# A fused attention and channel-mix kernel: v before k in the opening, low parts moved between VectorE and GpSimd, a doubling of k issued earlier

**Profiler page.** The page is one execution under the profiler, slowest core; times in us unless marked ns, Lnnn a source line. Parts: engine busy times, 40 slices in busy tenths (PEclk is TensorE's granted clock), DMA queues, the critical chain, the costliest instruction groups (busy, mean ns, idle before and its releaser), DMA issues.

```text
span 382.6 us, 6233 instructions; the slowest of 8 cores (379.6 to 382.6 us)
## 1 busy us (share of the span) xinstructions
PE 370.9 (97%) x1974; PEld 316.9 (83%) x1974; DVE 278.4 (73%) x686; ACT 234.9 (61%) x563; POOL 157.7 (41%) x219
## 2 busy tenths in 40 slices
PE   6899999999999999999999999999999999999996
PEld 4577888998989988888889988877887778888885
DVE  4587868877887779556397778776877988589514
ACT  4344458888888886565478887984756334733410
POOL 1341324365446543413215654774643666151000
PEclk9899999999999999999999999999999999999999
DMA  7954534446554555233325455465075111002002
GB/s 168 332 133 108 132 90 111 108 100 180 167 146 109 159 166 164 55 86 84 83 70 131 116 154 179 105 173 178 27 205 183 34 50 27 2 0 82 29 0 110
DMA packets 29423, 43.40 MB, mean 113 GB/s; under 512 B 4176, under 2 KB 10576, under 8 KB 29392
## 3 DMA queue, kind: packets, MB, share of 16 engines
q1 hardware_dynamic: 29392, 43.01, 41.0%
HBM read 20.98 MB, written 5.24 MB: 69 GB/s over the span
## 4 chain that ended last, share of the span: by engine, by line
PE 83%; DVE 5%; DMA 4%; POOL 4%; ACT 1%; issue 1%; SPq 1%; DVEq 0%; POOLq 0%
PE job L580 22%; PE score L675 9%; PE out L649 8%; PE tr L626 8%; PE job L594 8%; PE out L675 8%; PE job L667 6%; PE score L612 5%; PE score L615 5%; DMA first_stage<-wv 2%; PE out L594 2%; DMA heads_raw<-heads 2%; DVE mixed L1048 1%; POOL probs L1183 1%; POOL wo_second_parts L1164 1%
## 5 line engine op out<-in xcount | busy, mean ns | idle before, releaser
L1183 POOL TENSOR_SCALAR probs<-probs,inv_sums 128x256 f32<-128x256 f32 (+1 forms) x128 | 67.8, 543 | 120.6 <-DVE inv_sums L980 120.6
L808 ACT ACTIVATE probs<-probs,neg_max 128x256 f32<-128x256 f32 (+1 forms) x128 | 70.8, 558 | 17.1 <-DVE neg_max L973 16.8
L986 DVE TENSOR_TENSOR pT<-tr,pT 128x512 fp32r<-128x512 f32 (+1 forms) x96 | 53.1, 594 | 9.6 <-ACT pT L820 8.2
L973 DVE CUSTOM_DVE_ANT_0 probs<-score,band 128x256 f32<-128x256 f32 (+1 forms) x128 | 57.1, 482 | 3.6 <-PE score L615 2.6
L580 PE MATMUL job<-ctxT,wqk 128*128 128x512 f32 x192 | 54.5, 421 | 1.7 <-ACT ctxT L794 0.7
L820 ACT ACTIVATE pT<-tr 128x512 fp32r<-128x512 f32 (+1 forms) x96 | 45.1, 520 | 15.1 <-PE tr L626 14.8
L580 PE MATMUL job<-xT,wqk 128*128 128x512 f32 x180 | 47.2, 399 | 0.0
L626 PE MATMUL tr<-ident,probs 128*128 128x128 f32 x320 | 43.4, 273 | 0.7 <-POOL probs L1183 0.7
L580 PEld LDWEIGHTS job<-ctxT,wqk 128*128 128x128 f32 x192 | 35.2, 196 | 9.6 <-ACT ctxT L794 1.2
L649 PE MATMUL out<-pT,v 128*128 128x256 f32 (+3 forms) x256 | 42.4, 308 | 0.0
L626 PEld LDWEIGHTS tr<-ident,probs 128*128 128x128 f32 x320 | 36.8, 141 | 3.8 <-issue 1.1
(11 more groups left out here) (135 smaller groups left out, 626.3 us busy)
## 6 DMA issues: line engine op xcount, KB each, us to landing
k_twice<-k_hi SPq DMA_DIRECT2D x64, 128.0 KB, 3.1
q_stack<-q_parts SPq DMA_DIRECT2D x64, 128.0 KB, 2.3
heads<-out_sb SPq DMA_DIRECT2D x12, 256.0 KB, 3.5
heads_raw<-heads SPq DMA_DIRECT2D x8, 384.0 KB, 4.2
ring<-wk SPq DMA_DIRECT2D x9, 256.0 KB, 3.4
ring<-wq SPq DMA_DIRECT2D x9, 256.0 KB, 3.0
x<-x SPq DMA_DIRECT2D x8, 256.0 KB, 8.2
ring<-wo SPq DMA_DIRECT2D x8, 256.0 KB, 3.3
```

Of the source, the lines that this page charges most:

```text
L808: act.activation(probs[:, h, score_span(i)], probs[:, h, score_span(i)], ACT.Exp, bias=neg_max[:, c:c + 1], scale=-1.0, accum_out=sums[:, ...
L973: nc.vector.tensor_tensor_reduce(out=probs[:, h, score_span(i)], in0=score_ps[h][:, 0:n], in1=band[:, at_key:at_key + n], scale=-(HEAD ** ...
L986: dve.tensor_tensor(pT[:, h, LO, first:first + n, :], tr_ps[h][:, 0:n * P].rearrange("p (n m) -> p n m", m=P), pT[:, h, HI, first:first + ...
L1183: pool.tensor_scalar(probs[:, h, score_span(i)], probs[:, h, score_span(i)], inv_sums[:, c:c + 1], 1.0, ALU.mult, ALU.mult).then_inc(norme ...
```

**Timings so far.**

- device time, median of 3 (lowest to highest): 384.35 us (383.43 to 385.92)
- profiled execution, its device time: 384.62 us
- its span (slowest core 2; cores 379.6 to 382.6): 382.6 us
- TensorE busy: 370.9 us, 97%
- VectorE busy: 278.4 us, 73%
- ScalarE busy: 234.9 us, 61%
- GpSimd busy: 157.7 us, 41%
- DMA: 43.40 MB, mean 113 GB/s

**Computes.**

```python
# x, ctx: (16, 512, 512), float32; 16 heads of 64; window 128
q = layernorm(x) @ Wq; k = ctx @ Wk; v = ctx @ Wv          # (512, 1024) a batch
s = where(abs(i - j) > 128, -inf, q @ k.T / 8)             # a head at a time
x = x + tanh(g0) * ((softmax(s) @ v) @ Wo)
h = layernorm(x); prev = h shifted by one row
xr, xk = mu_r * h + (1 - mu_r) * prev, mu_k * h + (1 - mu_k) * prev
x = x + tanh(g1) * sigmoid(xr @ Wr.T) * (relu(xk @ Wk2.T) ** 2 @ Wv2.T)
```

**Change tried.** In the opening, the chunks come as ctx, v, ctx, v, and so on, with the first k's weights ninth; the four v tiles of the first batch are multiplied side by side in four banks as chunks arrive, then k, the transposes of x, the second k and q. Fewer chunks' low parts go to VectorE (7 instead of 10 in the opening), more to GpSimd. The jobs of the opening use all eight banks, and the second k's high part has a buffer of its own. In the tail, the low parts of o 4 and of the kept heads of the second tile go from GpSimd to VectorE, the last doubling of k is issued ahead of the loads and the store that stood before it, the split of o 5 moves a step later, heads (1, 0) are split in one place again, and GpSimd takes two chunks of the mix ahead of its shifts.

```diff
 def startup():
-    out = [split("ctx", 0, 0), split("k", 0)] + [split("ctx", 0, d) for d in range(1, DT)]
-    out += [split("v", 0, d) for d in range(DT)]
-    out += [job("k", 0), ("stats", 0, 0), job("v", 0, 0, 0), ("stats", 0, 1), ("apply", 0, 0), split("q", 0),
-            job("v", 0, 0, 1), ("apply", 0, 1), ("stats", 0, 2), ("stats", 0, 3), split("k", 1),
-            job("x", 0, 0), job("v", 0, 0, 2), ("apply", 0, 2), ("apply", 0, 3), split("ctx", 1, 0), job("x", 0, 1),
-            job("v", 0, 0, 3), job("x", 0, 2), job("x", 0, 3), split("ctx", 1, 1), job("k", 1),
-            split("ctx", 1, 2), job("q", 0), split("ctx", 1, 3), ("stats", 1, 0), split("q", 1), ("stats", 1, 1),
+    out = [split(name, 0, d) for d in range(DT) for name in ("ctx", "v")] + [split("k", 0)]
+    out += [("stats", 0, 0), ("stats", 0, 1), ("apply", 0, 0), ("stats", 0, 2), job("v", 0, 0, 0), ("apply", 0, 1),
+            split("k", 1), ("stats", 0, 3), ("apply", 0, 2), job("v", 0, 0, 1), ("apply", 0, 3),
+            job("v", 0, 0, 2), job("v", 0, 0, 3), split("q", 0), job("k", 0), split("ctx", 1, 0), job("x", 0, 0), job("x", 0, 1),
+            split("ctx", 1, 1), job("x", 0, 2), job("x", 0, 3), split("ctx", 1, 2), job("k", 1),
+            job("q", 0), split("ctx", 1, 3), ("stats", 1, 0), split("q", 1), ("stats", 1, 1),
...
         if s == LAST - 1:
-                    + [turn[2], ("heads", 0, 1), ("proj", 0, 0, 0), score[2]] + late + [value[0], score[3], value[1]])
+                    + [turn[2], ("heads", 0, 1), ("proj", 0, 0, 0), score[2], value[0], score[3], value[1]])
     if s == LAST:
-        return ([turn[0], score[0]] + early[0:1] + late[0:1]
+        return ([turn[0], score[0], split(*SPLITS[LAST - 1][1])] + early[0:1] + late[0:1]
...
-BY_VECTOR = [c for n, c in enumerate(CHUNKS[:15]) if n not in (6, 8, 9, 10, 12)]
+BY_VECTOR = [c for n, c in enumerate(CHUNKS[:15]) if n not in (5, 7, 8, 9, 10, 11, 12, 13)]
-BY_VECTOR += [("o", 6)]
+BY_VECTOR += [("o", 4), ("o", 6)]
...
-BANK_OF = [n % 4 if n < START_JOBS else n % 2 for n in range(len(JOBS))]
+JOB0, JOB1, OUT0, OUT1, SCORE0, SCORE1, TR0, TR1 = range(8)
+START_BANKS = [JOB0, JOB1, OUT0, OUT1, SCORE0, TR0, TR1, SCORE1] + [n % 4 for n in range(START_JOBS - 8)]
+BANK_OF = [START_BANKS[n] if n < START_JOBS else n % 2 for n in range(len(JOBS))]
...
+        second_k_hi = at("second_k_hi", X1 + 8 * KB, [P, N], F32R)
...
             load_x(1)
+            for c in range(FIRST_STAGE + RING, IN_START - 1):
+                load_chunk(c)
             double_k(0)
+            load_chunk(IN_START - 1)
...
-            for c in range(FIRST_STAGE + RING, IN_START):
-                load_chunk(c)
+            double_k(1)
             stack_q(0)
-            double_k(1)
             stack_q(1)
...
                 if s == LAST - 1:
+                    for c in loads.get(s, []):
+                        load_chunk(c)
                     load_heads(0, 2)
+                    store_heads(s - 2)
...
-                if s <= LAST:
+                if s == LAST - 2:
+                    pass
+                elif s <= LAST:
                     for c in loads.get(s + 1, []):
                         load_chunk(c)
                     if s - 1 in SPILLED:
                         store_heads(s - 1)
...
+            def project_v_first():
+                tiles = range(TILES)
+                for d in range(DT):
+                    for at_once in ([tiles] if d < DT - 1 else [[t] for t in tiles]):
+                        for a, c in ((HI, HI), (LO, HI), (HI, LO)):
+                            if (a, c) == (HI, HI):
+                                pe.wait_ge(split_hi, CHUNKS.index(("v", 0, d)) + 1)
+                            else:
+                                pe.wait_ge(*split_done(("ctx", 0, d) if a == LO else ("v", 0, d)))
+                            for t in at_once:
+                                last = pe.matmul(job_bank(("v", 0, 0, t))[:, :], ctxT[0][:, a, d, t * P:(t + 1) * P],
+                                                 wv_p[:, c, d, :], start=d == 0 and (a, c) == (HI, HI),
+                                                 stop=d == DT - 1 and (a, c) == (HI, LO))
+                        if d == DT - 1:
+                            last.then_inc(job_full, 1)
...
             def project_out(b, t, half=None):
                 if half in (None, 0):
                     pe.wait_ge(heads_lo, n + 1)
+                    if n == 1:
+                        pe.wait_ge(second_kept_lo, 1)
...
# ScalarE and VectorE, heads (1, 0)
-                    if tuple(what) == (LAST, 0):
-                        heads_hi_far(1, 0)
                     lower_half(*what)
-                elif kind == "heads" and tuple(what) == (1, 0):
-                    heads_hi_kept(1, 0)
...
-                elif kind == "values" and tuple(what) == (LAST, 0):
-                    heads_lo_far(1, 0)
-                elif kind == "heads" and tuple(what) == (1, 0):
-                    heads_lo_kept(1, 0)
...
# VectorE
+                if (kind, *what) == ("scores", LAST - 1, 2):
+                    chunk_lo(("o", 4))
+                elif (kind, *what) == ("values", LAST - 2, 1):
+                    second_tile_kept_lo()
...
# GpSimd
                 if (kind, *what) == ("scores", LAST - 1, 2):
-                    heads_lo_part(0, 1)
-                    chunk_lo(("o", 4))
+                    heads_lo_far(0, 1).then_inc(heads_lo, 1)
+            pool.wait_ge(xn_ready, TILES)
+            chunk_lo(("mr", 1))
+            chunk_lo(AFTER_STEPS[0])
             pool.wait_ge(small_done, 3)
             for m in range(TILES):
                 shift(0, m)
-            chunk_lo(("mr", 1))
-            for chunk in AFTER_STEPS[:2]:
-                chunk_lo(chunk)
+            chunk_lo(AFTER_STEPS[1])
```

More of the change, by code:

```diff
@@ L344, in program @@
         heads_hi, proj_full, x1_ready = sem("heads_hi"), sem("proj_full"), sem("x1_ready")
-        heads_lo = sem("heads_lo")
+        heads_lo, second_kept_lo = sem("heads_lo"), sem("second_kept_lo")
         ln_step2, rstd_ready2, xn_ready = sem("ln_step2"), sem("rstd_ready2"), sem("xn_ready")
@@ L384, in job_bank @@
         def job_bank(what):
-            return (job_ps + out_ps)[BANK_OF[JOBS.index(what)]]
+            return (job_ps + out_ps + score_ps + tr_ps)[BANK_OF[JOBS.index(what)]]
         def job_parts(what):
@@ L395, in job_parts, with k_hi_of @@
                 return [v[b][:, t, :, a, :] for a in (HI, LO)], job_bank(what)[:, :].rearrange("p (h d) -> p h d", h=VH)
-            dst = [q_parts[:, a, :] for a in (HI, LO)] if what[0] == "q" else [k_hi[:, :], None]
+            dst = [q_parts[:, a, :] for a in (HI, LO)] if what[0] == "q" else [k_hi_of(what[1])[:, :], None]
             return dst, job_bank(what)[:, :]
+        def k_hi_of(s):
+            return second_k_hi if s == 1 else k_hi
         def of_head(h):
@@ L458, in double_k @@
                         sp.dma_start(k_twice[to * HEAD:(to + 1) * HEAD, s % 2, h, :].bitcast(F32),
-                                     k_hi[h * HEAD:(h + 1) * HEAD, :].bitcast(F32)).then_inc(k_doubled, 16)
+                                     k_hi_of(s)[h * HEAD:(h + 1) * HEAD, :].bitcast(F32)).then_inc(k_doubled, 16)
             def load_heads(b, t):
@@ L564, in project_qk @@
                 src = xT[b] if name == "q" else ctxT[b]
-                first = name == "k" and s == 0
                 if half != 1:
                     bank_free(what)
-                    if not first:
-                        pe.wait_ge(*split_done(weights_for(name, s)))
+                    pe.wait_ge(*split_done(weights_for(name, s)))
                     if name == "q":
@@ L575, in project_qk @@
                     d, a, c = order[n]
[L576 to L579, removed]
                     last = pe.matmul(bank[:, :], wqk[:, pair % 2, "qk".index(name), a, d, :], src[:, c, d, :],
@@ L600, in scores @@
                     pe.wait_ge(other_rows_zero, 2)
+                    pe.wait_ge(job_done, job_value(("k", 1)))
                 if i == 0:
@@ L623, in turn_probs @@
                         pe.wait_ge(tr_done, m - 1)
+                    else:
+                        pe.wait_ge(job_done, START_JOBS)
                     pe.wait_ge(normed, 8 * s + 2 * q + h + 1)
@@ L728, in _ @@
                         turn_x(which)
+                    elif which == ("v", 0, 0, 0):
+                        project_v_first()
+                    elif which[:3] == ("v", 0, 0):
+                        pass
                     elif which[0] == "v":
@@ L798, in job_hi_part @@
                 act.wait_ge(job_full, job_value(what))
-                if what[0] in "qk" and what[1] > 0:
+                if what[0] in "qk" and what[1] > 0 and what != ("k", 1):
                     act.wait_ge(q_stacked if what[0] == "q" else k_doubled, 64 * what[1])
@@ L826, in lower_half, with heads_hi_part @@
```

(37 more changed lines are left out.)

**Predicted.** TensorE, busy 179.97 of the 180 us from 60 to 240, was taken to set the time, so opening gains reach the end almost whole. 384.35 - 4.1 (opening) - 0.4 (tail) = 379.8 us, range 377.7 to 382.3.

**Outcome.** The kernel now needs 0.56% less time.

| | before | after |
|---|---|---|
| device time, median, 8 runs each, side by side | 383.38 us | 381.55 us (381.27 to 382.37) |
| ratio to before, 95% interval | | 0.9944 (0.9922 to 0.9966) |
| profiled execution, its device time | 384.62 us | 382.11 us |
| its span, slowest core (all cores) | 382.6 us (379.6 to 382.6) | 379.7 us (376.8 to 379.7) |
| TensorE busy | 370.9 us | 367.7 us |

The kernel became faster by 0.56%, about 2.1 us. The prediction had 1.2%.

What follows compares the result with a forecast made beforehand.

Steps and rivals of the forecast that it cites:

- 4.1 us from the opening: Opening: the first q projection ends near 31.2 us instead of 35.26, and the gain reaches the end almost whole.
- 0.4 from the tail: Tail: 0.7 us back from two fewer low parts and the earlier doubling, less 0.3 for heads (1, 0) together.
- The likelier outcome of the forecast: Whole kernel: faster by over 1%, chance 0.62; within 1% had 0.35, slower by over 1% 0.03.
- The start of the opening: Opening: the first multiplication can still start at 5.4 us, and the next chunk pairs land by 10.6, leaving no gap.
- From the first multiplication to q: Opening: VectorE's 14.0 us of work before q ends at 28 to 28.5, TensorE waiting 1 us for it.
- The clock: Opening, TensorE: multiplications take 0.43 us until 10.6 us, then 0.24 at the fast clock.
- Two low parts taken from GpSimd: Tail, 240 to 262 us: with the doubling issued earlier, two low parts less on GpSimd give 0.7 us back.
- The doubling of k issued first: Tail: issued earlier, it was counted together with the two low parts in the 0.7 us gained.
- Splitting the second batch's first heads in one place: Tail: taking heads (1, 0) together again costs about 0.3 us at the start of the second projection.
- its strongest counter: Opening: x lands late, statistics start at 16.5 us, q ends at 33.4, the tail loses half a microsecond; 383.0 us.

Runs made afterwards that it cites:

- five kernels with this opening: The change, its opening alone, and the change with low parts, DMA order or mix chunks put back; ratios to before 0.9944, 0.9989, 0.9981, 0.9949, 0.9982.
- the opening mended: Against the whole change: v's weights laid out by halves and the four small loads issued early; 380.31 us, ratio to before 0.9880.

**Why the prediction was right and where it was wrong.**

The main cause of the measured 0.56% is the tail, not the opening. With the tail of the change alone the kernel stood at 0.9931 of before; with its opening alone at 0.9989, its interval reaching 1.0005. In the tail two things carry it: two low parts that went from GpSimd to VectorE (put back alone, the kernel stood at 0.9981) and two weight chunks of the channel mix whose low parts GpSimd makes earlier, ahead of its shifts (put back alone, 0.9982).

The forecast was 379.8 us, 4.1 us from the opening and 0.4 from the tail. Its range of 377.7 to 382.3 held the 381.55 us measured, but by luck: by their ratios the opening alone brought 0.4 us (-0.2 to 1.0) and the tail alone 2.6 us (1.8 to 3.5), so two errors the opposite way offset each other in part. The likelier outcome of the forecast, faster by over 1%, did not come.

**The start of the opening: the step that failed.** The prediction let the first multiplication begin at 5.4 us, as before, since the first two chunks were expected to land as they had. In the profiled execution it is at 7.56 us on the median core, and over five kernels with this opening 21 of 40 cores started after 6.5 us. The second chunk is now one of v's instead of k's, cut out of rows twice as long. ScalarE could begin on it at 4.8 to 7.6 us; on k's chunk in that place it began at 4.1 to 5.8 before. Its packets of 2 KB took 142 to 316 ns on average on the eight cores, those of k's chunk 89 to 128. VectorE does not make up for it: on the slowest core it began the statistics of x at 13.20 us and then stood 2.33 us for the late v. With v's weights laid out so that a chunk is one piece, and the four small loads (mu, tanh) early, the second chunk's packets took 84 to 144 ns, all cores began at 4.8 to 5.8 us, and the kernel took 380.31 us, 0.9880 of before. That is the ratio that the prediction had given to the change itself, but with a tail worth several times the 0.4 us of its sum.

**From the first multiplication to q: held in length.** The prediction had 23.0 us from 5.4 to 28.4, with VectorE's statistics and low parts as the bound and TensorE waiting 1 us. Measured were 23.09 on the median core, with a wait of 1.6 us on every core. Here too two errors offset each other: on a core of the change that started at 5.45 us VectorE began the statistics at 13.06 us instead of 14 and took 15.8 us instead of 14.0, with two of the four applications (the normalisation of x) at 1.4 to 1.5 us instead of 0.6. The clock: projections of 0.43 us at the 1.2 GHz level until 10.9 us on an early core (the prediction had 10.6, from no row) and 13.6 on a late one, then 0.23, at 2.4 GHz. The Trainium skill (TensorE: Matmul & The Clock Gate, "What's actually happening") says that the default state is throttled and that activity releases it; the traces agree, since here the engine was busy without a gap from the first projection until the rise.

**The baseline: like was not compared with like.** The gain of 4.1 us was taken against 35.26 us for the end of q before. That was the slowest core; its q began at 32.38 where the median core's began at 30.45. The forecast end of 31.2 was that of a core that starts early: in the change the slowest core's q ended at 33.99, and with the opening mended the latest at 32.0. On the median core the stretch from the first multiplication to q became 2.2 us shorter (25.27 to 23.09), and in the profiled execution the late start took that back.

**A wait that was not in the sum.** In the changed order of the DMA queue the four small loads stand behind loads that wait for GpSimd and behind a doubling of k. ScalarE then stood at the tanh, and the last ctx chunk behind it came 0.2 to 1.1 us late for TensorE; the stretch from q to the first scores went from 11.24 to 11.79 us, and with the loads early to 11.35.

**The tail: right in kind, too small, and a part missed.** Two low parts taken from GpSimd were put at 0.7 us. Measured were 1.0 from the first multiplication with the first set of Wo's chunks to that with the second; with the two put back on GpSimd alone the kernel lost 1.2 us over this stretch and the next and stood at 0.9981. The doubling of k issued first was counted in with them; with its old place in the queue the kernel stood at 0.9949, so it shows no worth. Splitting the second batch's first heads in one place was to cost 0.3 us. The stretch in which it lies was 26.3 us on four cores before and is 26.6 in the change, which bears that out; but on the other four it had been 26.7 to 27.8, with TensorE waiting up to 1.2 us for those heads, and there the change is the shorter one (this part was not tried by itself). And the low parts of two mix chunks that GpSimd makes ahead of its shifts were left out of the sum: they are worth 0.8 us, and with them alone put back the kernel stood at 0.9982. VectorE's subtraction took 1.78 us beside them and 0.68 without. The Trainium skill (SBUF — State Buffer, "Who interferes with whom") states the rule: a VectorE instruction with two inputs in SBUF contends with a GpSimd instruction that reads SBUF. The trace agrees, with these two numbers.

**What stays open.** Why packets of the strided chunk are slower on some cores and executions and not on others was not tried; the runs show only that all eight cores start early once the layout is changed. The layout and the early small loads were not tried apart, so the 2.5 us between the change and the mended kernel are not divided between them. On three of 40 cores with v's old layout x landed late as well, the case that the prediction had as its strongest counter; whether the layout causes that is not shown.

**What to carry to other kernels.**

When chunks are reordered, what comes second is read by its own layout and not by the landing time of what stood there before. Where only the slowest of eight cores counts, an opening that is faster on some cores gives nothing as long as others are late: in each of five profiled executions at least three of the eight started after 7.1 us. Follow each in-order queue, ScalarE's and the DMA's alike, past the moved line: a small load that slipped behind a waiting one cost about half a microsecond here. And work of GpSimd is best put where VectorE does not read two operands from SBUF beside it: the same two chunks cost 0.8 us in one place and nothing that shows in another.

**What the runs showed of the hardware that was not expected.**

- A chunk of 128 rows of 2 KB, 4 KB apart, loaded in the first microseconds by all cores: packets of 142 to 316 ns on average by core in the change (86 to 322 in the four other kernels with it). The same 256 KB in one piece: 84 to 144 ns. The commonest packet takes 84 ns in both.
- The granted clock in the rows of 5 to 12 us is 1.00 on core 0 of the change, while the multiplications of that stretch take 0.43 us, the 1.2 GHz level: the length of a multiplication tells the level there, the column does not.
- In the 180 us from 60 to 240 the granted clock is 1.00 with TensorE busy for 179.95 us on the slowest core of the change, and over the whole span it is 0.998 to 1.000 on all eight cores.
